# A graph kernel on one core: another order of the rank steps, and another order of SP's loads in the first hop

### What is the reference?

```
edge_index = stack([src, dst])
h = relu(layernorm(x));  x = x + L0(edge_index, h)
h = relu(layernorm(x));  x = x + L1(h, edge_attr, weights, edge_index)
h = relu(layernorm(x));  x = x + L2(h, edge_index)
h = relu(layernorm(x));  x = x + L3(edge_index, h)

L0:  for 3 hops:  m = rsqrt(deg[row]) * x[col];  x = segment_sum(m, row) * rsqrt(deg);  acc += x
L1:  msgs = mlp2(x)[src] * mlp2(edge_attr) * dp_scale;  layernorm(x + segment_sum(msgs, dst) * res_w)
L2, L3:  for 3 hops:  x = segment_sum(w[:, None] * x[src], dst);  acc += x
```

### Which lines change?

Four edits. FROM becomes 4, so that `assemble` and the first record come one turn later; the last 14 records follow behind the loop. `step` builds tile 0 of the next group, does `remain` and pick 0, builds tiles 1 to 3, closes the next group, and then does picks 1 to 3. `own` also waits for all picks of the group that used the same buffers before. In the first hop, the load of rows becomes a function; rows 0 and 1 are loaded behind the 14 first `d_record`, and `load` of group g issues keys, joins, rows of g+2, and then `d_record` of g+14.

```diff
-            FROM = NTR - NG // TG
+            FROM = NTR - NG // TG + 1
...
                     with act.Fori(FROM + 1, NTR) as i:
                         both(i)
+                    for b in range(TG):
+                        record(NTR, b)
...
                         if reused(i, b, 2):
                             dve.wait_ge(s_x[a], (g - 1) * GR)
+                            dve.wait_ge(s_pick[a], (g - 1) * GR)
...
                         if ahead(i, b):
                             own(a, *after_of(i, b, g))
-                        for k in range(GR):
-                            if ahead(i, b):
+                            build(a, *after_of(i, b, g), 0)
+                        remain(a, i, b, g)
+                        pick(a, i, b, g, 0)
+                        if ahead(i, b):
+                            for k in range(1, GR):
                                 build(a, *after_of(i, b, g), k)
+                            close(a, *after_of(i, b, g))
+                        for k in range(1, GR):
                             pick(a, i, b, g, k)
-                            if k == 0:
-                                remain(a, i, b, g)
-                        if ahead(i, b):
-                            close(a, *after_of(i, b, g))
...
+                    def rows(g):
+                        if g >= NB:
+                            sp.wait_ge(*sums.summed(g - (NB - 1)))
+                        sp.dma_start(rec[g % NB], sview[g]).then_inc(s_rec_in[g % NB], 16)
+
                     def load(i, b, g):
-                        if g + 2 * RD < NG:
-                            d_record(g + 2 * RD)
                         if g >= 2:
                             sp.wait_ge(s_sel, g - 1)
                         load_keys(sp, 0, g, kr[b % 2], s_kr[b % 2])
                         sums.load(sp, i, b, g)
-                        if g >= NB:
-                            sp.wait_ge(*sums.summed(g - (NB - 1)))
-                        sp.dma_start(rec[b % NB], sview[g]).then_inc(s_rec_in[b % NB], 16)
+                        if g + 2 < NG:
+                            rows(g + 2)
+                        if g + 2 * RD < NG:
+                            d_record(g + 2 * RD)
                     for g in range(2 * RD):
                         d_record(g)
+                    rows(0)
+                    rows(1)
                     order.landed(sp)
                     groups(sp, load)
```

### Where does the old version spend its time?

One profiled execution on the slowest core, in us unless ns is written; L12 is line 12 of the kernel. 1 busy time (PEld: TensorE's weight loads), 2 busy tenths in 40 slices (PEclk: granted clock), 3 DMA queues, 4 the chain that ended last, 5 costly groups with the idle time before them and its releaser, 6 DMA issues. The chain is left out here.

```text
span 10797.3 us, 118621 instructions
## 1 busy us (share of the span) xinstructions
PE 7043.0 (65%) x25794; PEld 5122.0 (47%) x25794; DVE 5365.3 (50%) x21331; ACT 3586.8 (33%) x11394; POOL 6680.7 (62%) x6677
## 2 busy tenths in 40 slices
PE   7588767755567954440188861888889088898900
PEld 4344433324456743330166651767667067677700
DVE  9688766652232311115455555666666766222210
ACT  0011100102331100006556555767767567211100
POOL 7777772666415777770276631767677077676777
PEclk9899988875555555555555555555555555555555
DMA  4222211244436632224333325878766688795511
GB/s 134 57 44 38 42 27 30 60 63 102 99 77 84 105 57 48 48 41 187 120 74 72 72 67 104 118 110 116 111 98 90 150 112 118 91 99 78 75 42 40
DMA packets 1491510, 890.02 MB, mean 82 GB/s; under 512 B 1261100, under 2 KB 1299048, under 8 KB 1490948
## 3 DMA queue, kind: packets, MB, share of 16 engines
q0 software_dynamic: 213248, 189.76, 22.4%
q1 hardware_dynamic: 601112, 499.16, 16.4%
q10 hardware_dynamic: 676716, 196.73, 7.7%
HBM read 603.97 MB, written 286.87 MB: 83 GB/s over the span
## 5 line engine op out<-in xcount | busy, mean ns | idle before, releaser
L1373 POOL DMA_INDIRECT work<-table,work x3136 | 3121.1, 995 | 2042.8 <-DVE work L1402 1093.5
L953 PE MATMUL bank<-work 128*128 128x64 f32 x7056 | 2422.7, 447 | 1433.3 <-DMA work<-table,work 1058.2
L956 PE MATMUL bank<-work 32*128 32x64 f32 x7820 | 2679.3, 444 | 467.7 <-ACT work L965 465.3
L953 PEld LDWEIGHTS bank<-work 128*128 128x128 f32 x7056 | 1765.1, 310 | 1859.1 <-issue 1471.5
L956 PEld LDWEIGHTS bank<-work 32*128 32x128 f32 x7820 | 1944.8, 308 | 938.4 <-ACT work L965 494.5
L965 ACT ACTIVATE work<-bank 32x64 f32<-32x64 f32 x3920 | 853.2, 218 | 3327.3 <-PE bank L956 2951.4
L302 ACT ACTIVATE work<-work 128x64 f32<-128x64 f32 x4704 | 1798.2, 432 | 106.3 <-DVE work L293 52.6
L1663 POOL DMA_INDIRECT acc<-x,work x784 | 758.8, 968 | 753.2 <-DVE work L1766 528.3
L1402 DVE TENSOR_SCALAR work<-end_idx 128x7 int32 (+1 forms) x464 | 90.1, 196 | 2006.6 <-DMA work<-table,work 2005.6
L269 DVE BATCH_NORM_STATS2 work<-work 128x6 f32<-128x64 f32 x4704 | 634.4, 211 | 697.4 <-DMA work<-s_rec 557.7
L638 POOL DMA_INDIRECT acc<-node_tab,acc x784 | 750.1, 957 | 257.8 <-issue 257.8
(11 more groups left out here) (164 smaller groups left out, 8354.7 us busy)
## 6 DMA issues: line engine op xcount, KB each, us to landing
work<-skey SPq DMA_DIRECT2D x560, 448.0 KB
table<-work ACTq DMA_DIRECT2D x336, 224.0 KB, 4.5
work<-table,work POOLq DMA_INDIRECT x3136
work<-xd SPq DMA_DIRECT2D x84, 448.0 KB, 3.9
z<-zeros ACTq DMA_DIRECT2D x64, 392.0 KB
work<-lowrow SPq DMA_DIRECT2D x196, 128.0 KB, 3.0
acc<-in_x SPq DMA_DIRECT2D x28, 896.0 KB, 4.6
acc<-z SPq DMA_DIRECT2D x28, 896.0 KB, 6.3
```

Of the source, the lines that this page charges most:

```text
L953: ins = nc.tensor.matmul(o, sel[:, k, :], rows[:, k, :], start=True, stop=not before)
L956: ins = nc.tensor.matmul(o, self.join[b % 2][:, k, :], self.inn[(b + k + 1) % 2], start=False, stop=True)
L1373: nc.gpsimd.indirect_dma_start(got[b % NB][:, k, :], None, source, bass.IndirectOffsetOnAxis(ap=gidx[b % NB][:, k:k + 1], axis=0)).then_in ...
```

### What were the times without the change?

| what | us |
|---|---|
| median of the runs | 10754.09 |
| the profiled execution, its own time | 10799.04 |
| its span, first to last instruction | 10797.3 |
| POOL, PE, DVE, ACT busy over the span | 6680.7, 7043.0, 5365.3, 3586.8 |
| first rank build to last record put | 437 to 2359 |
| first hop | 2367 to 3267 |

### What did the forecast say?

No engine was full: VectorE and TensorE worked in turns in the ranks, and first-hop rows waited in SP's queue. 190 plus 267 is 457 us less: 10342 profiled, 10297 for the median; range 10240 to 10460.

### What happened to the run time?

The edit saved 4.3% of the run time.

The changed kernel takes 10292.27 us, the median of four runs (10272.68 to 10297.73), against 10753.3 for the kernel before on the same chip: a ratio of 0.9572, with a 95% interval of 0.9557 to 0.9588. Its profiled execution took 10289.74 us (span 10287.9). The forecast was 10297.

A forecast was written before the change was run, and what follows sets the result against it.

The forecast's parts named there:

- Step order: Rank stage: periods of 7.65 us (first array) and 7.2 (second) instead of 9.16 and 9.81.
- Rival 1: Rank stage: new order gives nothing, TensorE falls to 1.2 GHz; last put 90 us later, time 10577; chance 0.08.
- Assembly: Between rank groups and record puts: starts at 1640 us, with gathers ending at 1615 and landing soon after.
- Records: Puts after the assembly: POOL the slower side, 9.26 us a record, last put 2168 instead of 2358, 190 less.
- POOL beside VectorE: Rank stage, POOL's descriptor calls: 0.956 us from the nearest row plus an estimated 0.02; upper end 1.40.
- Rival 3: VectorE starves POOL as in `tables`: 1.71 us a call, last put 332 later, time 10819; chance 0.03.
- First hop: 9.70 us a group instead of 14.30, 258 less, and start 9 earlier: 267 less, bounds 220 to 275.
- Rival 2: First hop paced by POOL or keys, say 12 us a group: 134 and 9 less, time 10421; chance 0.08.
- The range: Whole kernel: 10249 (505 less) to 10435 (319 less); for 8 times in 10, 10240 to 10460.

The follow-up runs named there:

- the second experiment: Changed kernel with only the old order of `step` put back and the added wait removed, FROM = 4 and the new first hop kept: 10627.5 us, ratio 0.9883.
- the kernel with two norms and nine records ahead: Changed kernel with two alternating sets of norm statistics in the first hop and 9 records issued ahead of the loop instead of 14: 10260.77 us, ratio 0.9503.
- the grouped kernel: Two norm sets, nine records ahead, and in `tables` each group's seven low one-hot rows written before its seven high rows: 10201.96 us, ratio 0.9478.
- the base: Changed kernel with two sets of norm statistics and nine records ahead, run once more for comparison in `tables`: 10228.44 us, ratio 0.9494.

### Why was the prediction right?

- **Step order.** The period taken for the second array was 7.2, measured 7.29 (1200.0 to 1608.3 over 56). For the first it was 7.65, measured 7.43 (720.3 over 97): close 97 came at 1161.9, not 1183, since the first array's groups are longer by 0.14 and not by the 0.45 taken for the edge MLP. Of the 3.50 us of wait 0.15 to 1.5 were to stay at `remain`; next to nothing stays there (6.3 us in 56 groups). The one that stays is `own`'s, 0.28 where 0.15 was estimated. VectorE's own work bounds the group, 6.89 us (7.17 less 0.28) where 6.61 was read before. Rival 1's clock did not come: 0.98, not 0.85. The prediction held that the 2.61 us gap of TensorE had brought that clock down. The first array had such gaps beside a clock of 0.93 (2.70 in the earlier trace rows), so one gap alone does not tell; what the runs show is that the clock goes with the order of `step`, 0.84 with the old one put back. The price of rival 1 was too low: the second experiment, old order and later turn, put the last record at 2479 and not at 2448, since the rival let all 56 records go at POOL's pace and the first 42 go at the groups'.
- **Assembly.** 1640 was forecast, 1640.5 measured, but by luck, since two errors cancel: VectorE was ready at 1610, not 1628, and the gathers' end moved from 1615 to 1637. The 0.02 us a gather, named as POOL's price but not added to the gathers' end, is what did it (0.955 and 0.957 before; 0.985 and 0.978 after); over 924 gathers it came to 22 us and so decided the assembly, where the prediction had let VectorE decide it. FROM therefore shows no gain beyond the stage's spread.
- **Records.** 9.26 a record was forecast; 7 times 1.321 is 9.25. This too hides two small errors: puts within a record start 1.300 us apart and not 1.28, and the change of record costs 0.15 more and not 0.3. Last put 2168 forecast, 2167.3 measured. POOL is the bound, as forecast, and 98 more calls cost their full interval.
- **POOL beside VectorE.** Rival 3 (1.71 us a call) did not come: 1.31. Its premise, that the tables' pace is the price of f16 work, is not what the runs show: the same instructions went at 1.32 us a call in two other executions, and grouped by kind they let the median gather through in 944 ns. By the Trainium skill, "SBUF — State Buffer", section "SBUF: two separate sides", a transfer from GpSimd's queue can't write descriptors while VectorE runs a two-port mode. In which mode these f16 instructions run, no run here shows. The trace agrees in part: beside VectorE busy without a pause 231 of 252 gathers took under 1.5 us, which speaks against a general price, and the 21 longer ones all end as a VectorE instruction ends (below).
- **First hop.** 9.70 forecast and measured; the start 9 earlier forecast, 10.3 measured (82.6 against 92.9 us from stage start to first root); 267 forecast, 267.2 measured. Rival 2 did not come: SP does wait for POOL's puts (205.8 us), but catches up. POOL becomes the bound as soon as the chain is shortened to 8.63 with 14 records ahead.
- **The range.** One sum is off: the slow end, 319 us less, adds the 52 of the ranks to the middle of the first hop, 267. With the 220 that is named as its bound it is 272, a time of 10482, outside the 10240 to 10460 that was settled on. The result did not come near it.

### What carries over to other kernels?

When two engines work in turns, look for work of the group before that can stand between handing over and the first thing needed back; here three picks filled it, and a wait of 3.50 us a group fell to 0.28. Once one wait is gone, ask which queue is next: here it was POOL's number of calls, and moving the assembly cost 121 us without the new order and brought nothing measurable with it. In a transfer queue, a load starts only when the waits ahead of it are over. Before, the rows stood behind the `joins` load of their own group and its wait of 605.7 us in all; issuing them two groups ahead took that wait off their path and brought some 260 us, while moving `d_record` back brought 7. Ask which wait in the queue holds the load, and issue it early enough to stand clear of that one.

### What was not expected of the hardware?

A gather beside VectorE's alternating f16 instructions (256 and 392 wide, a pair every 0.427 us) goes at one of two paces, kept for as long as VectorE does this work: 1.709 us from start to start, four pairs, with 1.40 us a gather, or 1.322, with 1.02. One and the same kernel showed both in two executions, 35 us apart in that stage. Of the eleven profiled executions with these instructions in `tables`, nine went at the first pace and two at the second. With the two widths in runs of seven the median fell to 0.944, while the mean, 1.068, did not fall below the faster pace's. The timeline of POOL in the kernel before, and then in the first run of the kernel with two norms and nine records ahead, shows the two paces.

```profile
99.33 1.41 POOL L452 DMA_INDIRECT work<-in_x,dst_idx  x1 [0.30 <-issue]
101.04 1.40 POOL L452 DMA_INDIRECT work<-in_x,dst_idx  x1 [0.30 <-issue]
102.75 1.41 POOL L452 DMA_INDIRECT work<-in_x,dst_idx  x1 [0.30 <-issue]
```

```profile
99.95 1.02 POOL L452 DMA_INDIRECT work<-in_x,dst_idx  x1 [0.30 <-issue]
101.27 1.01 POOL L452 DMA_INDIRECT work<-in_x,dst_idx  x1 [0.30 <-issue]
102.59 1.02 POOL L452 DMA_INDIRECT work<-in_x,dst_idx  x1 [0.31 <-issue]
```

Where a gather is held, it ends with a VectorE instruction. In the grouped kernel each of the 21 gathers over 1.5 us ends 0.02 to 0.05 us before the end of a 256 wide instruction; for 14 of them that is the first one behind a run of seven 392 wide. One of them, with VectorE's instructions beside it:

```profile
181.25 2.46 POOL L452 DMA_INDIRECT work<-in_x,dst_idx  x1 [0.30 <-issue]
181.82 1.70 DVE L478 TENSOR_SCALAR acc<-steps,acc 128x392 f16<-128x392 f16 x7
183.44 0.67 DVE L474 TENSOR_SCALAR acc<-steps,acc 128x256 f16<-128x256 f16 x3
```

The gather ends at 183.71, and the first of these three 256 wide instructions at 183.74. At the slower pace every gather of the changed kernel between 60 and 320 us ends 0.02 or 0.03 us before the end of a 256 wide instruction, at the faster one every gather 0.08 or 0.09 before that of a 392 wide one. So the two engines go in step. What decides at the start which of the two paces is taken, and why an instruction of the one width lets POOL through, stays open. A step of about 35 us among the single times of one kernel, as the base's one of 10198, fits the faster pace; it was seen as such in profiled executions only.
